# A message-passing layer with a GRU on one core: the b2 product inside the slot sums, and the node update with transposes two groups ahead

**Profile.** The page is one execution under the profiler, slowest core; times in us unless marked ns, Lnnn a source line. Parts: engine busy times, 40 slices in busy tenths (PEclk is TensorE's granted clock), DMA queues, the critical chain, the costliest instruction groups (busy, mean ns, idle before and its releaser), DMA issues.

```text
span 4649.0 us, 118999 instructions
## 1 busy us (share of the span) xinstructions
PE 4389.3 (94%) x40243; PEld 3934.1 (85%) x40243; DVE 3742.9 (81%) x5932; ACT 1925.2 (41%) x4489; POOL 3397.8 (73%) x3573
## 2 busy tenths in 40 slices
PE   7999999699999989999979999998999997999997
PEld 6999999588888878888868888887888886888886
DVE  8787876488888768888868888877888886888886
ACT  3555555244444434444434444433444443444443
POOL 5777777477777767777767777776777776777776
PEclk8999999799999989999989999998999998999998
DMA  4444444244444334444424444433444443444443
GB/s 107 116 119 116 120 115 120 70 110 110 110 120 111 106 82 113 110 110 114 116 73 118 111 111 110 112 98 93 117 113 110 112 118 73 118 112 110 110 111 82
DMA packets 339907, 500.51 MB, mean 108 GB/s; under 512 B 135898, under 2 KB 289308, under 8 KB 339880
## 3 DMA queue, kind: packets, MB, share of 16 engines
q1 hardware_dynamic: 189566, 436.55, 31.5%
q0 software_dynamic: 113920, 58.55, 8.7%
q10 hardware_dynamic: 36394, 5.07, 0.7%
HBM read 437.75 MB, written 62.13 MB: 108 GB/s over the span
## 4 chain that ended last, share of the span: by engine, by line
PE 45%; POOL 27%; issue 14%; DVE 7%; DMA 5%; ACT 1%; POOLq 0%; DVEq 0%; ACTq 0%
POOL xg L487 26%; PE g_ps L1205 20%; PE cand_ps L1189 8%; PE slot_bank L1239 5%; DMA xg<-node_table,idx_now 5%; PE eh_ps L1171 4%; PE slot_bank L1222 4%; PE eh_ps L1189 3%; DVE xm L875 2%; PE cand_ps L1123 1%; DVE pick L851 1%; PE slot_bank L1249 1%; DVE xg L899 1%; PE slot_bank L1242 1%; ACT xs_in L610 0%
## 5 line engine op out<-in xcount | busy, mean ns | idle before, releaser
L487 POOL DMA_INDIRECT xg<-node_table,idx_now x3410 | 3250.0, 953 | 1150.5 <-issue 1117.7
L1205 PE MATMUL g_ps<-xm,eh 128*128 128x224 f32 x9672 | 2208.8, 365 | 43.8 <-DVE xm L875 43.8
L628 ACT COPY g_sb<-g_ps 128x448 f32<-128x448 f32 (+1 forms) x2604 | 1335.1, 525 | 1591.8 <-PE g_ps L1205 1586.2
L1205 PEld LDWEIGHTS g_ps<-xm,eh 128*128 128x128 f32 x9672 | 1756.3, 193 | 200.7 <-ACT g_sb L628 79.1
L875 DVE TENSOR_TENSOR xm<-xg,mask_bank 128x1344 f32<-128x1344 f32 x744 | 1239.4, 1666 | 197.4 <-DMA xg<-node_table,idx_now 187.0
L1189 PE MATMUL cand_ps<-h_parts,pick 128*128 128x416 f32 (+1 forms) x3224 | 834.6, 385 | 16.6 <-DVE pick L851 14.1
L899 DVE TENSOR_REDUCE xg<-kept 128x64 f32<-128x832 f32 (+1 forms) x744 | 732.1, 984 | 25.6
L894 DVE TENSOR_TENSOR kept<-cand_ps,chunk_mask 128x416 f32<-128x416 f32 x806 | 457.6, 586 | 346.5 <-PE cand_ps L1189 324.0
L1189 PEld LDWEIGHTS cand_ps<-h_parts,pick 128*128 128x128 f32 x3224 | 600.1, 195 | 30.0 <-issue 17.5
L1189 PE MATMUL eh_ps<-h_parts,pick 128*128 128x416 f32 (+1 forms) x2480 | 561.8, 369 | 22.8 <-DVE h_parts L840 22.8
L1239 PE MATMUL slot_bank<-g_sb,w_sb 128*32 128x182 f32 x11904 | 497.5, 319 | 3.1 <-ACT g_sb L628 3.1
(11 more groups left out here) (143 smaller groups left out, 1695.4 us busy)
## 6 DMA issues: line engine op xcount, KB each, us to landing
eh<-eh_rows SPq DMA_DIRECT2D x311, 832.0 KB
lo_now<-lo_rows SPq DMA_DIRECT2D x374, 256.0 KB
xg<-node_table,idx_now POOLq DMA_INDIRECT x3410
eh_rows<-eh SPq DMA_DIRECT2D x63, 832.0 KB, 4.0
attr<-attr_t SPq DMA_DIRECT2D x63, 214.5 KB
slot_rows<-slot_sb ACTq DMA_DIRECT2D x186, 22.8 KB
node_table<-mh SPq DMA_DIRECT2D x42, 64.0 KB
agg<-slot_rows,row_idx POOLq DMA_INDIRECT x150, 2.4
```

The lines of the kernel that those rows point to most:

```text
L487: pool.indirect_dma_start(xg[u][:, t, :], None, table, bass.IndirectOffsetOnAxis(ap=idx_now[u][:, t:t + 1], axis=0))\
L628: nc.scalar.copy(g_sb[:, :, t:t + k, :], g_ps[q % G_BANKS][:, 0:k * TC].rearrange("k (t i r) -> k i t r", i=D, r=SLOTS))\
L1205: last = nc.tensor.matmul(g_ps[q % G_BANKS][:, (t % 2) * TC:(t % 2 + 1) * TC], eh[u][:, t * K:(t + 1) * K], xm[u][:, t, :, :].rearrange("p ...
```

**Timings so far.**

| what | value |
|---|---|
| median of 3 runs | 4649.85 us (4649.65 to 4656.34) |
| profiled execution, own time / span | 4650.75 us / 4649.0 us |
| busy: PE, PEld, DVE, ACT, POOL | 94%, 85%, 81%, 41%, 73% of the span |
| chain that ended last, by engine | PE 45%, POOL 27%, issue 14%, DVE 7%, DMA 5% |
| mean granted TensorE clock | 0.957 |

**Computes.**

```python
eh = jax.nn.relu(e_feat @ en1_w.T + en1_b)
w_e = (eh @ en2_w.T + en2_b).reshape(-1, D, D)
for _ in range(STEPS):                                   # 6
    msg = jnp.einsum('ei,eio->eo', out[src], w_e)
    agg = jax.ops.segment_sum(msg, dst, num_segments=n_nodes) + conv_bias
    m = jax.nn.relu(agg)
    h = _gru_cell(m, h, gru_wih, gru_whh, gru_bih, gru_bhh)
    out = h

def _gru_cell(x, h, wih, whh, bih, bhh):
    ...
    r = jax.nn.sigmoid(ir + hr)
    z = jax.nn.sigmoid(iz + hz)
    n = jnp.tanh(inn + r * hn)
    return (1.0 - z) * n + z * h
```

**Change tried.** The product with `b2_sb` is issued between the products of i = 15 and i = 16 of the slot sums rather than after i = 31, and the semaphore that ScalarE waits for is raised by the last of the 32. In the node update three loops over the groups become written-out sequences on TensorE, ScalarE and VectorE. The bodies `sums` and `state` hold the instructions of the loop before, unchanged.

```diff
             def gates_out(rounds, steps):
-                for g in range(GROUPS):
-                    transposed(g, rounds)
-                    ... (sigmoid, then tanh, of group g)
+                transposed(0, rounds)
+                transposed(1, rounds)
+                sigmoid(0)
+                transposed(2, rounds)
+                tanh(0)
+                sigmoid(1)
+                tanh(1)
+                sigmoid(2)
+                transposed(3, rounds)
+                tanh(2)
+                sigmoid(3)
+                transposed(4, rounds)
+                tanh(3)
+                sigmoid(4)
+                transposed(5, rounds)
+                tanh(4)
+                transposed(6, rounds)
+                sigmoid(5)
+                tanh(5)
+                sigmoid(6)
+                tanh(6)
...
             def update(rounds, steps, loaded, base, parts=True):
-                for g in range(GROUPS + 1):
-                    ... (sums of group g, then state of group g - 1)
+                sums(0)
+                sums(1)
+                sums(2)
+                state(0)
+                sums(3)
+                state(1)
+                state(2)
+                sums(4)
+                state(3)
+                sums(5)
+                sums(6)
+                state(4)
+                state(5)
+                state(6)
...
             def gate_products(rounds, steps):
-                for g in range(GROUPS):
-                    transposes(g, ...); products(g, ...)
+                features(0)
+                features(1)
+                gate(0)
+                features(2)
+                gate(1)
+                gate(2)
+                features(3)
+                gate(3)
+                features(4)
+                gate(4)
+                features(5)
+                features(6)
+                gate(5)
+                gate(6)
...
             def slot_sums(n, m):
                 for i in range(D):
                     q = i % 4
-                    nc.tensor.matmul(sum_ps[q * D:(q + 1) * D, :], w2_sb[:, i, :],
-                                     g_sb[:, i, :, :].rearrange("k t r -> k (t r)"),
-                                     start=(i < 4), stop=(i >= D - 4 and q > 0), tile_position=(0, q * D))
-                nc.tensor.matmul(sum_ps[0:D, :], b2_sb[:, :], xs_t[:, :], start=False, stop=True,
-                                 tile_position=(0, 0)).then_inc(sum_made, 1)
+                    if i == D // 2:
+                        nc.tensor.matmul(sum_ps[0:D, :], b2_sb[:, :], xs_t[:, :], start=False, stop=False,
+                                         tile_position=(0, 0))
+                    last = nc.tensor.matmul(sum_ps[q * D:(q + 1) * D, :], w2_sb[:, i, :],
+                                            g_sb[:, i, :, :].rearrange("k t r -> k (t r)"),
+                                            start=(i < 4), stop=(i >= D - 4), tile_position=(0, q * D))
+                last.then_inc(sum_made, 1)
```

More of the change, by code:

```diff
@@ L72 @@
 SLOT_FILL = ZERO // (TB * P // D) * (TB * P // D)
-assert BATCHES * TB == TILES and ITERS * 2 == BATCHES and ITERS > CH
+assert GROUPS == 7 and BATCHES * TB == TILES and ITERS * 2 == BATCHES and ITERS > CH
 def chunks(g):
@@ L583, in gates_out, with sigmoid @@
             def gates_out(rounds, steps):
-                for g in range(GROUPS):
-                    transposed(g, rounds)
+                def sigmoid(g):
                     act.wait_ge(node_made, rounds * GROUPS + (g + 1))
@@ L589, in gates_out, with tanh @@
                         .then_inc(rz_ready, 1)
+                def tanh(g):
                     act.wait_ge(pre_ready, steps * GROUPS + (g + 1))
                     nc.scalar.activation(cand2[:, chunks(g), :], cand[:, chunks(g), :], ACT.Tanh).then_inc(n_ready, 1)
+                transposed(0, rounds)
[19 more added lines that the diff above has]
+                tanh(6)
             first_features(0)
@@ new lines, in sums, with state @@
+                def sums(g):
+                    k = group_size(g)
+                    dve.wait_ge(agg_in[g], loaded(k))
+                    a = agg[:, chunks(g), :]
+                    link(nc.vector.tensor_tensor(a, a, conv_sb[:, :].unsqueeze(1).broadcast_to([P, k, D]),
+                                                 ALU.add), base)
+                    nc.vector.tensor_scalar_max(mh[:, chunks(g), 0:D], a, 0.0).then_inc(m_ready, 1)
+                def state(q):
+                    k = group_size(q)
+                    c1, c2 = cand[:, chunks(q), :], cand2[:, chunks(q), :]
+                    dve.wait_ge(rz_ready, steps * GROUPS + (q + 1))
+                    gp = node_ps[q % 2][:, :].rearrange("p (c f) -> p c f", f=4 * D)
+                    link(nc.vector.tensor_tensor(c1, gates[:, chunks(q), 0:D], gp[:, 0:k, 3 * D:4 * D],
+                                                 ALU.mult), base)
+                    nc.vector.tensor_tensor(c1, c1, gp[:, 0:k, 2 * D:3 * D], ALU.add).then_inc(pre_ready, 1)
+                    dve.wait_ge(n_ready, steps * GROUPS + (q + 1))
+                    link(nc.vector.tensor_tensor(c1, mh[:, chunks(q), D:2 * D], c2, ALU.subtract), base)
+                    link(nc.vector.tensor_tensor(c1, c1, gates[:, chunks(q), D:2 * D], ALU.mult), base)
+                    nc.vector.tensor_tensor(mh[:, chunks(q), D:2 * D], c1, c2, ALU.add).then_inc(h_ready, 1)
@@ L1143, in gate_products, with features, gate @@
             def gate_products(rounds, steps):
-                for g in range(GROUPS):
+                def features(g):
                     transposes(g, rounds * GROUPS, rounds * GROUPS + (g + 1))
+                def gate(g):
                     if g >= 2:
```

**After the run.** Change in run time: -0.42%.

| | before | after |
|---|---|---|
| median | 4649.75 us (6 runs) | 4632.02 us (6 runs, 4620.64 to 4635.36) |
| ratio after / before, 95% interval | | 0.9958 (0.9947 to 0.9968) |
| profiled execution, own time / span | 4650.75 / 4649.0 us | 4620.64 / 4618.9 us |
| mean granted TensorE clock | 0.957 | 0.963 |
| busy PE / POOL | 94% / 73% | 95% / 73% |

The change saves 17.7 us.

The account below looks back on a forecast made before the run. The prediction took the node update to be bound by its chain of waits across TensorE, ScalarE and VectorE. About 21 us there (5 times 4 and 1) and about 2 us from the b2 product gave 4627 us, range 4595 to 4643.

Parts of the forecast that it names:

- The update saves about 4 us in five steps and 1 us in the first: Node update: copy off the loop saves at most about 4 us in five updates, 1 us in the first; about 21 us.
- the copy leaves the loop: Node update: ScalarE's copy is done during an earlier group's products; 0.70 us at six handovers, 4.2 us an update.
- the gathers leave room: Node update: last gather issued at 1643.5 us, updates after the first end about 15 us later, allowing about 4 us.
- TensorE and ScalarE's order end the gain: Node update: products of 2.06 us plus transposes per group, and tanh behind a copy, limit it to about 4 us.
- The b2 product gives about 2 us: Slot sums: first column group keeps nine products wherever the ninth is put and stays longest; about 2 us saved.
- all hidden at 56 us: Slot sums: upper case, the b2 product's 0.30 us hidden in all 186 places, 56 us; not expected.
- The strongest way to the other side: Slot sums: middle product delays three column groups, 0.2 us a turn, 37 us, about 4664 us; slower by over 0.2%: 0.07.

**Why the prediction was right, and what it missed.**

The main cause of the measured 17.7 us is the order of the node update. With that order alone the kernel took 4623.53 us against 4642.07 on the same chip, 18.5 us less; with the b2 product moved alone it took 4641.92 us, no difference.

**The update saves about 4 us in five steps and 1 us in the first: right in sum.** The prediction took the 0.70 us of ScalarE's copy, from its start to the start of the next products, off each of six handovers between groups. Updates 2 to 6 lasted 27.7 us on average and now last 24.6, so 3.1 us less; the first went from 33.8 to 33.1. What counts for the time is the pause of GpSimd between steps, since its gathers run back to back at 1.25 us through steps 2 to 6. From the last gather of source rows (`xg`) of a step to the first of the next there were 46.4 to 49.3 us, now there are 43.2 to 43.6. Over all steps, with the end of the kernel, this gives 20.7 us in the two traces against the 21 of the prediction, and 17.7 us in the medians. From the second step on the pauses shrank by about 0.9 us a step more than the updates, because the updates also began that much sooner after the last `xg` gather; why was not followed up.

**The step that held only in part: the copy leaves the loop.** The prediction had the copy of every next group done while an earlier group's products run, worth 0.70 us at each of six handovers. In the kernel with the new order and 7 gathers of `agg` a step in place of 25, where the gathers no longer interfere, this is so for the second, third and seventh group: the second and third group's products run back to back, 3.62 us for both. TensorE still waits for the copy ahead of the fourth, fifth and sixth group (0.76, 0.76 and 0.55 us), since their transposes stand directly ahead of their products (for the sixth, with only the seventh's short transposes between) and not two groups ahead. What leaves the loop there is the sigmoid, the two VectorE operations and the start of the tanh; the transposes come into it, and a handover takes 3.66 us in place of 4.07. So a handover gains 0.4 to 0.5 us where the copy is still waited for and 1 to 2.4 us where it was done ahead, in place of 0.70 at each of the six.

**The size came from another limit than the copy.** The prediction said that the gathers leave room, as the last is issued at 1643.5 us and the update ends 15 us later, and that TensorE and ScalarE's order end the gain. The new order is worth more than its 4 us: with the 7 gathers the changed update took 22.3 us on average, about 5.4 less than the old order, which stayed at 27.8 us with the same 7 gathers. With all 25, the gathers end the gain: 25 times 1.25 us, then 12.0 us from the last gather to the next step's first one, and this is 11.9 to 12.2 us in every step, where it was 15 to 18 after the first. The 2.3 us of landing, the last two groups and the store of the table lie in it. So there was room, 3 to 6 us a step, as the prediction said, and the change used all of it. That this room is about the 4 us that the prediction added up from the copy is luck: the order gives more, by another way, and the gathers cut it back.

**The b2 product gives about 2 us: it gives nothing that can be measured, and for two reasons of which the prediction had one.** It said that the column group which takes the product has nine products wherever the ninth stands, and stays the longest. That is what the traces show: from the first product of the slot sums to the next work TensorE takes 2.89 us with it at the end and 2.90 us with it in the middle, and in both the last two passes, 0.47 us, run alone. The Trainium skill's page "TensorEngine Tiling (Array Packing)", section "Key Properties", says that tiles operate independently; the trace agrees, as three passes of the other groups start between the two of the moved product, but the one group with more work still sets the end. The second reason is that TensorE's time there hardly counts. The prediction put all hidden at 56 us. With the product left out altogether the slot sums took 2.60 us, and the kernel 4640.21 us against 4642.07. In steps 2 to 6 the turns average 22.5 us, which is GpSimd's 18 gathers at 1.25 us, while TensorE's ordinary turn is 21.4 to 21.7 us. Only in the first step, with turns of 25.7 us, did the omission show in the trace, as 9 us.

**The strongest way to the other side did not come.** It had the extra product in the middle hold up the three other column groups as well, for 0.2 us a turn. They hardly waited: they started again 0.18 us after the start beside the product, where a round takes 0.16 us. With the product moved alone the time is 0.9997 of before (0.9988 to 1.0007).

**What bounds the kernel was read only in part.** TensorE is busy 94% of the span and GpSimd 73%, and the prediction never said that GpSimd sets steps 2 to 6. The Trainium skill's page "Perfetto Trace Analysis", section "Identifying the Most-Contended Engine", calls occupancy a fair measure for GpSimd and a poor one for the matmuls of TensorE. The second half agrees with this case; the first does not, since a GpSimd that gathers without a pause shows 0.94 us busy of every 1.25, the other 0.30 counting as idle; and TensorE, busy 94%, got 0.29 us less to do in a turn without the b2 product, with no measurable gain.

**What to carry to other kernels.**

Find the engine whose instructions follow each other at a constant interval through a whole stage, whatever its busy share: it sets the stage, and a change elsewhere is worth only what it takes from that engine's pauses. Price a reordering of a boundary by the pause of that engine across it, with the last arrival plus the tail behind it as the floor; here 12 us, which by this account further lookahead would not shorten unless it shortened the tail itself; no run tried it. When work is meant to run ahead, check in the trace, group by group, that the wait is gone: here it was gone for three groups and stayed for three. Moving a product in the order of column groups that run side by side gained nothing here, as the same group kept the most products.

**What the runs showed of the hardware.**

An indirect gather of 128 rows takes GpSimd 1.25 us from start to start (0.94 us busy), some 3,400 times in every trace with all gathers; 558 of them in a row varied by 0.5% from trace to trace (695.5 to 699.2 us). Between two kernels that differ in nothing of the gathers this alone moves the time by some microseconds a step, so the difference of two single traces is no measure of a change this small. Where the traces of before and after record the landing of a gather of `agg`, it came 2.2 to 3.3 us after the issue, 2.3 to 2.4 in the median.

With the b2 product in the middle, the product whose end raises the semaphore (i = 31, in the fourth column group) is not the last to run: the two passes of the first group start at 2025.64 us and run to 2026.11. ScalarE's copy of the sums, which waits for that semaphore, nevertheless started after them, at 2026.19 us, and it started after the end of the last pass in all 186 turns of this trace (the ends of passes are modelled by the profile).

Leaving the b2 product out lowered the mean granted TensorE clock: 0.950 to 0.954 in its ten runs, against 0.959 to 0.964 in the eleven runs with the product moved alone. Of its 150 turns in steps 2 to 6, 14 took over 25 us, and none did with the product moved; but the trace of before, with the product, has 11 (clock 0.957), and that of after 4 (0.963). So more long turns, in which TensorE waits, went along with a lower clock; that the waits are the cause was not tested.
